# Graph attention kernel: pairs of chunks summed in one PSUM bank

### Which function is being tuned?

```python
N, E = 3125, 50000            # nodes, edges; DIM = 256, H = 16 heads, D = 8
qkv = x @ Wqkv + bqkv
qe = q[s] * SCALE + rpe_q ; ke = k[t] + rpe_k
compat = einsum('ehd,ehd->eh', qe, ke)
attn = segment_softmax(compat, s)                # per source node
msg = (v[t] * attn[..., None]).reshape(e, DIM)
out = segment_sum(msg, s, num_segments=n)        # <- the stage of the change
x = layernorm(x + out)
...                                              # the recurrent layer follows
```

### What was edited?

Chunks 2m and 2m+1 now share one PSUM bank: the even chunk's matmul starts the sum, the odd one's is added to it, and VectorE adds the bank to the tile of the even chunk, one sum per pair. Where the odd chunk belongs to another tile than the even one, its 0/1 matrix is made all zero (`twin`), so that it adds nothing. Such an odd chunk is the first of its tile; the schedule writes a list `lone` of these, one entry for each tile but the first, and 24 chunks are done again, one at a time, in straight-line code after the loop: each engine reads the chunk's number into a register, SyncE also reads from it the address of the rows. Entries of the list that need no second pass point at a chunk whose 0/1 matrix is zero. Ten short operations of VectorE in stage exchange make the list.

```diff
--- before.py
+++ after.py
@@ -957,6 +957,8 @@
         words = old[:, HOT * (P + J):].bitcast(F32)
         firsts, numbers, nodes = (words[:, a * J:(a + 1) * J] for a in range(3))
         few = lambda a, dt=F32: words[:, 3 * J + a * NT:3 * J + (a + 1) * NT].bitcast(dt)
+        own = words[0:1, 3 * J + 8 * NT + 2 * P:3 * J + 13 * NT + 2 * P].rearrange("p (a t) -> p a t", a=5)
+        odd, odd_i = own[:, 0:3, :], own[:, 3:5, :].bitcast(I32)
         slotT = words[0:QJ, 3 * J + 8 * NT:3 * J + 8 * NT + 2 * P].bitcast(BF16)
         lob_in = [sem(f"lob_in{a}") for a in range(2)]
         key_in = [sem(f"key_in{a}") for a in range(2)]
@@ -1274,6 +1276,16 @@
                     link(dve.tensor_tensor_scan(ends, s.ones[:, 0:NT], s.tot_b[:, :], 0.0, ALU.mult, ALU.add))
                     link(dve.tensor_tensor(upto, upto, tiles, ALU.subtract))
                     link(dve.tensor_tensor(ends, ends, s.tot_b[:, :], ALU.subtract))
+                    link(dve.tensor_copy(odd_i[:, 0, :], upto[0:1, :]))
+                    link(dve.tensor_scalar(odd_i[:, 1, :], odd_i[:, 0, :], 1, None, ALU.bitwise_and))
+                    link(dve.tensor_copy(odd[:, 0, :], odd_i[:, 1, :]))
+                    link(dve.tensor_scalar(odd[:, 1, :], tiles[0:1, :], 1.0, None, ALU.min))
+                    link(dve.tensor_tensor(odd[:, 0, :], odd[:, 0, :], odd[:, 1, :], ALU.mult))
+                    link(dve.tensor_tensor(odd[:, 1, :], odd[:, 0, :], upto[0:1, :], ALU.mult))
+                    link(dve.tensor_copy(s.lone[0][:, :], odd[:, 1, :]))
+                    link(dve.tensor_scalar(odd[:, 2, :], odd[:, 0, :], -float(J), float(J), ALU.mult, ALU.add))
+                    link(dve.tensor_tensor(odd[:, 2, :], odd[:, 2, :], odd[:, 1, :], ALU.add))
+                    link(dve.tensor_copy(s.lone[1][:, :], odd[:, 2, :]))
                     link(dve.scalar_tensor_tensor(out=node, in0=upto, scalar=float(P), in1=ends, op0=ALU.mult, op1=ALU.subtract))
                     link(dve.tensor_tensor(node, node, s.start[:, :], ALU.add))
                     link(dve.tensor_copy(node_i, node))
@@ -1638,6 +1650,8 @@
 
 def stage_attend(nc, s):
 
+
+    LONE = NT - 1
     with ExitStack() as ctx:
         sb, pb, sem = makers(nc, ctx, "attend")
         ps = [pb(f"att_ps{a}", [P, 512], F32) for a in range(G)]
@@ -1645,6 +1659,8 @@
         msg = sb("msg", [P, 2, G, UW], F32)
         oh = sb("oh", [P, 2, G, P], F32)
         off = sb("off", [P, 2, P], F32)
+        twin = sb("twin", [P, J // 2], F32)
+        lone_made = sem("lone_made")
         minus = s.validS
         negated, off_made, even_made, odd_made = sem("negated"), sem("off_made"), sem("even_made"), sem("odd_made")
         val_in = [sem(f"val_in{a}") for a in range(4)]
@@ -1662,6 +1678,15 @@
                         for q in range(G):
                             at = sp.snap(first[group * G + q], min_val=0, max_val=E)
                             sp.dma_start(val[:, group, q, :], s.rows[bass.ds(at, P), 0:DIM]).then_inc(val_in[group], 16)
+                chunk = [sp.alloc_register(f"att_lone{q}") for q in range(G)]
+                for group in range(LONE // G):
+                    sp.load(chunk, s.lone[0][0:1, 1 + group * G:1 + (group + 1) * G])
+                    sp.wait_ge(weighted, J + group * G + G)
+                    for q in range(G):
+                        c = sp.snap(chunk[q], min_val=0, max_val=J - 1)
+                        sp.load(first[q:q + 1], s.start_of[0][0:1, bass.ds(c, 1)])
+                        at = sp.snap(first[q], min_val=0, max_val=E)
+                        sp.dma_start(val[:, group, q, :], s.rows[bass.ds(at, P), 0:DIM]).then_inc(val_in[group], 16)
 
             @block.gpsimd
             def _(pool):
@@ -1676,6 +1701,17 @@
                                                val[:, group, q:q + 2, :].rearrange("p g (h d) -> p g h d", h=H),
                                                s.score[:, bass.ds(g + q, 2), :, None].to_broadcast([P, 2, H, DIM // H]),
                                                ALU.mult).then_inc(weighted, 2)
+                chunk = [pool.alloc_register(f"att_lone{q}") for q in range(G)]
+                for group in range(LONE // G):
+                    pool.load(chunk, s.lone[0][0:1, 1 + group * G:1 + (group + 1) * G])
+                    pool.wait_ge(val_in[group], J * 4 + 16 * G)
+                    for q in range(G):
+                        c = pool.snap(chunk[q], min_val=0, max_val=J - 1)
+                        pool.wait_ge(summed, J + group * G + q + 1)
+                        pool.tensor_tensor(msg[:, group % 2, q, 0:DIM].rearrange("p (h d) -> p h d", h=H),
+                                           val[:, group, q, :].rearrange("p (h d) -> p h d", h=H),
+                                           s.score[:, bass.ds(c, 1), :].rearrange("p g h -> p (g h)")[:, :, None]
+                                           .to_broadcast([P, H, DIM // H]), ALU.mult).then_inc(weighted, 1)
 
             @block.scalar
             def _(act):
@@ -1702,6 +1738,14 @@
                             act.wait_ge(summed, g + 2 * o + 2)
                             act.activation(oh[:, half, 2 * o + 1, :], off[:, o % 2, :], ACT.Relu, bias=s.ones[:, 0:1],
                                            scale=-1.0).then_inc(odd_made, 1)
+                chunk = [act.alloc_register(f"att_lone{q}") for q in range(G)]
+                for group in range(LONE // G):
+                    act.load(chunk, s.lone[0][0:1, 1 + group * G:1 + (group + 1) * G])
+                    act.wait_ge(summed, J + group * G + G)
+                    for q in range(G):
+                        c = act.snap(chunk[q], min_val=0, max_val=J - 1)
+                        act.activation(msg[:, group % 2, q, DIM:UW], s.score[:, bass.ds(c, 1), :].rearrange("p g h -> p (g h)"),
+                                       ACT.Copy).then_inc(copied, 1)
 
             @block.tensor
             def _(pe):
@@ -1709,17 +1753,24 @@
                 with pe.Fori(0, J // FOUR) as n:
                     i = pe.snap(n * FOUR)
                     for group in range(4):
-                        g, half, g_half = i + group * G, group % 2, n * TWO + group * (G // 2)
+                        g, half, pair = i + group * G, group % 2, n * TWO + group * (G // 2)
                         pe.wait_ge(copied, g + G)
                         for q in range(G):
                             if q % 2 == 0:
-                                pe.wait_ge(even_made, g_half + q // 2 + 1)
+                                pe.wait_ge(even_made, pair + q // 2 + 1)
+                                pe.wait_ge(added, pair + q // 2 + 1)
                             else:
-                                pe.wait_ge(odd_made, g_half + q // 2 + 3)
+                                pe.wait_ge(odd_made, pair + q // 2 + 3)
                             pe.wait_ge(weighted, g + q // 2 * 2 + 2 + FOUR)
-                            pe.wait_ge(added, g + q + 1)
-                            pe.matmul(ps[q][:, 0:UW], oh[:, half, q, :], msg[:, half, q, :], start=True,
-                                      stop=True).then_inc(summed, 1)
+                            pe.matmul(ps[half * 4 + q // 2][:, 0:UW], oh[:, half, q, :], msg[:, half, q, :], start=(q % 2 == 0),
+                                      stop=(q % 2 == 1)).then_inc(summed, 1)
+                for k in range(LONE):
+                    pe.wait_ge(copied, J + k + 1)
+                    pe.wait_ge(lone_made, k + 1)
+                    pe.wait_ge(weighted, J + k + 1 + FOUR)
+                    pe.wait_ge(added, J // 2 + k + 1)
+                    pe.matmul(ps[k % G][:, 0:UW], oh[:, k // G % 2, k % G, :], msg[:, k // G % 2, k % G, :], start=True,
+                              stop=True).then_inc(summed, 1)
 
             @block.vector
             def _(dve):
@@ -1727,10 +1778,17 @@
                 dve.sem_inc(added, G)
                 dve.sem_inc(odd_made, 2)
 
-                dve.tensor_scalar(minus, s.relS[:, 0:J], -1.0, None, ALU.mult).then_inc(negated, 1)
+                by_two = lambda a: a.rearrange("p (m k) -> p m k", k=2)
+                tiles = by_two(s.base[0][:, :])
+                dve.tensor_tensor(twin[:, :], tiles[:, :, 0], tiles[:, :, 1], ALU.is_equal).then_inc(zeroed, 1)
+                dve.wait_ge(zeroed, 1)
+                dve.scalar_tensor_tensor(out=twin[:, :], in0=by_two(s.relS[:, 0:J])[:, :, 1], scalar=1.0, in1=twin[:, :],
+                                         op0=ALU.add, op1=ALU.mult).then_inc(zeroed, 1)
+                dve.wait_ge(zeroed, 2)
+                dve.tensor_scalar(by_two(minus)[:, :, 1], twin[:, :], -1.0, 1.0, ALU.mult, ALU.add).then_inc(negated, 1)
                 for acc in s.acc:
                     dve.memset(acc[:, :, :], 0.0).then_inc(zeroed, 1)
-                dve.wait_ge(zeroed, 2)
+                dve.wait_ge(zeroed, 4)
 
                 def onehot(n, slot, q):
```

(36 more changed lines are left out.)

### What did one profiled run look like?

One profiled execution on the slowest core, in us unless ns is written; L12 is line 12 of the kernel. 1 busy time (PEld: TensorE's weight loads), 2 busy tenths in 40 slices (PEclk: granted clock), 3 DMA queues, 4 the chain that ended last, 5 costly groups with the idle time before them and its releaser, 6 DMA issues. The chain is left out here.

```text
span 2208.3 us, 37446 instructions
## 1 busy us (share of the span) xinstructions
PE 1458.8 (66%) x6652; PEld 824.0 (37%) x6652; DVE 1465.2 (66%) x4166; ACT 619.3 (28%) x1336; POOL 1067.8 (48%) x1066
## 2 busy tenths in 40 slices
PE   2873566566566665888302888842788777887896
PEld 0321333333333334666301655521333333343453
DVE  4976435444543445999798889897656666556387
ACT  1751444444444440000202555520000000000243
POOL 3001766666766770000001888842777777777000
PEclk9995777777767885555655999985888989887798
DMA  5513777777767647999001777743333333334201
GB/s 115 149 58 102 270 254 278 256 250 264 266 247 242 262 151 239 340 338 325 1 0 51 212 216 217 216 134 106 105 105 105 105 105 105 105 105 100 34 25 35
DMA packets 248938, 363.81 MB, mean 165 GB/s; under 512 B 62423, under 2 KB 192240, under 8 KB 248804
## 3 DMA queue, kind: packets, MB, share of 16 engines
q1 hardware_dynamic: 162004, 175.44, 25.9%
q0 software_dynamic: 53248, 156.99, 21.0%
q10 hardware_dynamic: 33552, 29.84, 4.3%
HBM read 243.85 MB, written 124.89 MB: 167 GB/s over the span
## 5 line engine op out<-in xcount | busy, mean ns | idle before, releaser
L1179 POOL DMA_INDIRECT rows<-exchange_row,exchange_idx x416 | 421.2, 1012 | 222.8 <-ACT exchange_row L1088 132.3
L1865 POOL DMA_INDIRECT neighbours_nbr<-h_rows,src_of x416 | 395.2, 950 | 179.4 <-PE neighbours_nb_ps L1902 66.4
L1675 POOL TENSOR_TENSOR attend_msg<-attend_val,scores_or_h 128x512 f32<-128x512 f32 x208 | 213.6, 1061 | 413.4 <-DMA attend_val<-rows 401.3
L1902 PE MATMUL neighbours_nb_ps<-neighbours_nbr,neighbours_oh 128*128 128x272 f32 x832 | 298.3, 470 | 110.2 <-DMA neighbours_nbr<-h_rows,src_of 48.2
L1164 PE MATMUL exchange_psV<-tab,exchange_hot 128*128 x1248 | 331.9, 391 | 0.0
L1088 ACT ACTIVATE exchange_row<-exchange_psV 128x512 f32<-128x512 f32 x416 | 235.1, 598 | 261.4 <-PE exchange_psV L1164 247.0
L1954 DVE TENSOR_TENSOR acc<-acc,neighbours_nb_ps 128x272 f32 x416 | 179.6, 432 | 168.5 <-PE neighbours_nb_ps L1902 167.6
L1721 PE MATMUL attend_att_ps<-attend_msg,attend_oh 128*128 128x272 f32 x832 | 220.4, 417 | 46.0 <-DVE acc L1754 26.8
L1902 PEld LDWEIGHTS neighbours_nb_ps<-neighbours_nbr,neighbours_oh 128*128 128x128 f32 x832 | 150.1, 209 | 242.0 <-DVE neighbours_nbr L1940 189.6
L1402 PE MATMUL scores_psQ<-tab,scores_hot 128*128 x1248 | 179.4, 283 | 65.6 <-DVE scores_hot L1412 36.8
L1721 PEld LDWEIGHTS attend_att_ps<-attend_msg,attend_oh 128*128 128x128 f32 x832 | 141.7, 190 | 124.5 <-DVE acc L1754 85.1
(11 more groups left out here) (330 smaller groups left out, 1975.0 us busy)
## 6 DMA issues: line engine op xcount, KB each, us to landing
attend_val<-rows SPq DMA_DIRECT2D x416, 128.0 KB, 2.4
scores_kq<-rows ACTq DMA_DIRECT2D x208, 128.0 KB
scores_kq<-rows SPq DMA_DIRECT2D x208, 128.0 KB, 3.8
scores_hot<-slotT SPq DMA_DIRECT2D x26, 512.0 KB
scores_or_h<-loT SPq DMA_DIRECT2D x25, 512.0 KB
scores_or_h<-keyT SPq DMA_DIRECT2D x25, 512.0 KB, 7.1
exchange_hot<-loD SPq DMA_DIRECT2D x24, 512.0 KB, 9.1
exchange_rec_in<-planes SPq DMA_DIRECT2D x416, 2.0 KB
```

The source lines that it names most:

```text
L1179: pool.indirect_dma_start(out=s.rows, out_offset=bass.IndirectOffsetOnAxis(ap=idx[:, j // G % 4, j % G:j % G + 1], axis=0), in_=row[:, j % ...
L1675: pool.tensor_tensor(msg[:, half, q:q + 2, 0:DIM].rearrange("p g (h d) -> p g h d", h=H), val[:, group, q:q + 2, :].rearrange("p g (h d) - ...
L1865: pool.indirect_dma_start(out=nbr[j % TWO][:, 0:DIM], out_offset=None, in_=s.h_dram, in_offset=bass.IndirectOffsetOnAxis(ap=s.src_of[:, j: ...
L1902: pe.matmul(ps[q % 4][:, 0:LW], oh[:, half, q, :], nbr[half * G + q][:, :], start=True, stop=True).then_inc(summed, 1)
```

### How fast was the old version?

| what | value |
|---|---|
| time, median of 3 runs (lowest to highest) | 2207.67 us (2205.97 to 2208.33) |
| the profiled execution's own time | 2210.01 us |
| its span | 2208.3 us |
| first load of the stage's rows issued | 1201.4 us |
| first and last matmul of the stage start | 1215.3 and 1463.7 us |
| stage norm's first work | 1467.47 us |
| TensorE / VectorE / GpSimd busy, 1300 to 1350 us | 43.41 / 44.84 / 41.94 us |
| granted TensorE clock in that stretch | 1.00 |

### What was predicted before the run?

SyncE's issue of the loads was taken to pace the loop; 7 us less lag, the second pass (stage end 15 to 29 us later) and up to 2 us of list made about 20 us: 2228 us, 2212 to 2243 in 8 of 10.

### Faster or slower?

The edit cost 0.98% of the run time.

The changed kernel took 2229.43 us (median of 6 runs) against 2208.0 us for the kernel before, a ratio of 1.0098 with a 95% interval of 1.0084 to 1.0111: about 21 us slower. The span of its profiled execution is 2226.8 us, where 2208.3 us stood before.

The account below looks back on a forecast made before the run.

Parts of the forecast that it names:

- The loop is paced by the loads' issue: Attend loop: SyncE's issue of 416 loads, 0.60 us each, already paces it; halving VectorE's sums does not make it faster.
- The lag at the loop's end: After the loop's last load lands near 1453 us: a quick VectorE ends the loop near 1460, 7 us sooner.
- The second pass costs 22 to 36 us of issue: Behind the loop: 24 loads in sequence with dependent reads; stage ends at 1482 to 1496 us, 15 to 29 later.
- My price for the dependent read: SyncE in the second pass: each register read whose result the address needs adds 0.3 to 0.9 us per load.
- From the end of the last issue to the last sum: End of second pass: last group lands (about 2.4 us), GpSimd weights eight chunks (about 5), last sums follow (1.5).
- The list costs up to 2 us: Stage exchange: the list's ten new operations cost up to 10 x 0.19 = 2 us of VectorE.
- 81 us of work off VectorE: Attend loop: halving VectorE's 0.39 us sums takes about 208 x 0.39 = 81 us of work from it.
- The way to the other side: Rival: busy VectorE sets issue pace; loop falls from 249 to 214 us, time about 2195; faster by over 0.2%: 0.08.

### Why the prediction of 2228 us was right

The main cause: the loop was already paced by SyncE's issue of 416 loads (249.2 us from the first to the last before, 248.6 us after), so dropping half of VectorE's sums shortened the stage by only 6.8 us, while the second pass over 24 lone chunks behind the loop lengthened it by 26.2 us. Together the stage grew from 266.2 to 285.6 us, 19.4 of the 21 us by which the time rose; the rest, small against the spread of the runs, was not taken apart.

**The loop is paced by the loads' issue.** I argued it from the trace before: the loads took 249 us, 0.60 us each on average, also at the start where nothing held them, and GpSimd was done with a turn's first group at 1309.6 us yet waited until 1324.92 for the next load into its buffer. That load went out at 1318.49, about 9 us after the buffer came free. (The pace is not even: 0.52 us per load, and a step of about 2.5 us between turns of 32.) This was shown. The changed kernel issues the same 416 loads in 248.6 us. With no second pass and a quarter of the bytes per load, the time stayed (2201.85 against 2200.69 us) and the DMA queue's share fell from 71.6% to 24.2%; with half the loads, and no second pass either, it fell to 2170.27 us. So it is the count of issues, not the bytes and not the engines behind.

The Trainium skill, on the page "DMA: Bandwidth & Descriptors", section "Issuing engines are not separate DMA queues", says that starting DMAs from several engines saves only the sequencer's issue time, "which is usually small relative to the DMA itself". The traces agree for one load, 0.52 us of issue against 2.4 us to landing; but many loads are under way at once here and the issues come one after another, and it is then the small time that sets the pace.

**The lag at the loop's end falls by about 7 us.** I expected the loop to end near 1460 us in place of 1466.7. It ended at 1460.0 us. With the second pass left out the kernel took 2200.69 us, 5.6 us less than before on the same chip: this is all that the pairs are worth here.

**The second pass costs 22 to 36 us of issue from 1451 us, and the stage ends at 1482 to 1496 us.** The 24 loads took 25.10 us, starting at 1453.58 after SyncE had left its loop, and the last sum ended at 1486.8. My price for the dependent read, a read whose place hangs on another read, was 0.3 to 0.9 us, an estimate that no row of the trace before supported; with one read of eight neighbouring addresses per group the loads took 16.15 us and the kernel 2221.15 us, which puts the read at 0.37 us, near the low end. The step of 2.8 us from the loop's last load to the pass's first one I had not priced. From the end of the last issue to the last sum it took 8.1 us, where I had 8.9.

**The list costs up to 2 us.** Its ten operations took 2.25 us; what of that reached the time, the runs cannot tell, as the stage's start varies by more than that between them.

**What was luck.** The terms as I wrote them, 15 to 29 us for the stage's end and up to 2 us for the list, add up to 15 to 31 us; I put the sum at about 20, under their middle of 23, and gave no reason. The time rose by 21.4 us and the last sum came 20.1 us later. The mechanism carried the range; that 2228 lies within 2 us of the measured 2229.43 us is luck, as the unknown price of the read alone left 14 us open.

**What was loose in it.** I took 81 us of work off VectorE. Its sums in the loop did fall from 160.9 to 89.3 us, but the 0/1 matrices grew from 94.8 to 122.7 us, so far less of VectorE came free. That changed nothing here, as VectorE was not the limit. Nor was the issue alone in setting the old pace: with half its loads left out the kernel before fell by 9.6 us only, because VectorE, with one sum per chunk and beside a busy GpSimd, needs 9.1 us for 16 chunks, against 9.6 at the loads' pace. Had I reckoned with the loads alone, a cure of the issue would have looked worth 30 us in either kernel; halving the loads gained that (30.4 us) only with the pairs, so the two limits are worth lifting together.

**The way to the other side**, that a busy VectorE sets the issue's pace and the loop falls to 214 us, did not happen: VectorE waited for TensorE after the change and the loads went out no faster. GpSimd's pace per pair that it used (1.03 us) is what the kernel with pairs, no second pass and half the loads showed, 1.017 us.

### What carries over to other kernels?

When several engines of a loop are nearly full, look at the start times of its DMA issues too: if the consumer waits for a load whose buffer has long been free, the issue or the moving of the loads paces the loop, and work taken from another engine gains only the lag at the end. A pass moved behind a loop runs with little around it to hide in, so price it by its slowest chain, here a register read, an issue, a landing and a group of eight, and not by its share of the work. To tell issue from bytes, keep the count and cut the size, then cut the count.

### What did the runs show of the hardware?

VectorE's 0/1 matrix (128x128 f32 from SBUF) has no fixed duration: on the same line of the changed kernel it took 0.75 us when VectorE and a gapless GpSimd went in step, and 0.28 us once GpSimd had stopped. The first row below is GpSimd's last work in the loop, four operations of which the last ends at 1457.95 us; the others are VectorE's.

```profile
1453.84 4.11 POOL L1700 TENSOR_TENSOR attend_msg<-attend_val,scores_or_h 128x512 f32<-128x512 f32 x4 [0.46 <-PE attend_att_ps L1765]
...
1456.26 0.75 DVE L1795 TENSOR_SCALAR attend_oh<-iota,by_source 128x128 f32<-128x128 f32 x1
...
1457.28 0.75 DVE L1795 TENSOR_SCALAR attend_oh<-iota,by_source 128x128 f32<-128x128 f32 x1
...
1458.29 0.28 DVE L1795 TENSOR_SCALAR attend_oh<-iota,by_source 128x128 f32<-128x128 f32 x1
```

A matrix's end goes with the end of an operation of GpSimd. The matrix that starts at 1457.28 ends at 1458.03, 0.08 us after GpSimd's last. All 128 matrices of this loop that took over 0.5 us end 0.08 to 0.09 us after the end of an operation of GpSimd, and in none of the seven profiles does a matrix of the loop lie wholly within one, while 152 of the changed kernel's 232 sums do. A matrix that starts shortly before such an end is short although GpSimd is at work, as here, where GpSimd's operation ends at 1312.90 and the matrix at 1312.98:

```profile
1311.84 1.06 POOL L1700 TENSOR_TENSOR attend_msg<-attend_val,scores_or_h 128x512 f32<-128x512 f32 x1
...
1312.69 0.29 DVE L1795 TENSOR_SCALAR attend_oh<-iota,by_source 128x128 f32<-128x128 f32 x1
```

The sums, which read PSUM, stay at 0.42 to 0.44 us with GpSimd at work or not, and GpSimd's own operation on two chunks keeps a median of 1.06 us in all runs. With GpSimd gapless, in the kernel with the pairs and half the loads, VectorE counts as busy for all of 1300 to 1350 us, although part of that is this waiting for GpSimd: a full VectorE in the profile need not be the limit. The Trainium skill, on the page "SBUF — State Buffer", section "Who interferes with whom", says that VectorE and GpSimd share one pair of SBUF ports under an exclusive lock; the ends above fit a lock, but no run here took GpSimd's SBUF access away to show the ports as the cause.

A register read whose place hangs on another read cost SyncE 0.37 us per load, and the step from one turn of the loads' loop to the next about 2.5 us; neither shows as busy time in the profile.
